# Blank matmuls in the first batch's attention, and the expert blocks' weight address read earlier, in a decoder layer on one core

**Profiler page.** One profiled execution on the slowest core, in us unless ns is written; L12 is line 12 of the kernel. 1 busy time (PEld: TensorE's weight loads), 2 busy tenths in 40 slices (PEclk: granted clock), 3 DMA queues, 4 the chain that ended last, 5 costly groups with the idle time before them and its releaser, 6 DMA issues.

```text
span 324.8 us, 8404 instructions
## 1 busy us (share of the span) xinstructions
PE 278.3 (86%) x2958; PEld 208.5 (64%) x2958; DVE 217.7 (67%) x585; ACT 178.9 (55%) x392; POOL 117.5 (36%) x168
## 2 busy tenths in 40 slices
PE   4573897899899999999999988599999999988781
PEld 4341755666667767767767756366767777977671
DVE  5503773664795895894895897627785555599984
ACT  1431747467767867858858856544445655431330
POOL 8431152032252253253153784500010000288772
PEclk9785799999999999999999997969999999999998
DMA  7538510088394393394370413211123121123211
GB/s 252 193 70 325 165 30 3 6 269 196 70 329 76 71 329 73 78 343 137 111 191 2 131 49 94 67 31 58 45 70 102 47 69 44 44 60 87 58 44 44
DMA packets 26556, 36.23 MB, mean 112 GB/s; under 512 B 3474, under 2 KB 22162, under 8 KB 26514
## 3 DMA queue, kind: packets, MB, share of 16 engines
q1 hardware_dynamic: 25106, 32.71, 34.3%
q0 software_dynamic: 1152, 2.75, 2.9%
q10 hardware_dynamic: 256, 0.23, 0.2%
HBM read 20.36 MB, written 10.67 MB: 96 GB/s over the span
## 4 chain that ended last, share of the span: by engine, by line
PE 44%; issue 21%; DVE 20%; POOL 9%; ACT 3%; DMA 1%; POOLq 0%; SPq 0%; DVEq 0%; ACTq 0%
DVE mx L1054 6%; PE pa L489 5%; PE ppv L611 4%; PE pu L588 4%; PE ps L624 4%; PE pu L719 3%; PE pa L561 2%; PE pa L509 2%; POOL grouped L1386 2%; DVE wex_l L1286 2%; PE pa L527 2%; PE pu L766 2%; PE pa L538 2%; PE pa L516 2%; PE pd L786 2%
## 5 line engine op out<-in xcount | busy, mean ns | idle before, releaser
L1054 DVE TENSOR_REDUCE mx<-pu 112x1 f32<-112x375 f32 x112 | 56.4, 540 | 7.4 <-PE pu L588 7.1
L882 ACT ACTIVATE pr<-ps 125x448 f32<-125x448 f32 x96 | 47.5, 543 | 9.3 <-PE ps L624 6.9
L588 PE MATMUL pu<-kp,qp 128*112 128x375 f16 x112 | 33.3, 346 | 6.7 <-DVE mx L1054 4.7
L624 PE MATMUL ps<-qp,kp 128*125 128x224 f16 x192 | 32.1, 280 | 1.0 <-ACT pr L882 0.7
L1326 POOL TENSOR_SCALAR kf<-kf 128x512 f32<-128x512 f32 x16 | 16.7, 1045 | 33.8 <-ACT kf L833 33.3
L624 PEld LDWEIGHTS ps<-qp,kp 128*125 128x125 f16 x192 | 20.8, 141 | 10.1 <-ACT pr L882 4.9
L588 PEld LDWEIGHTS pu<-kp,qp 128*112 128x112 f16 x112 | 13.6, 129 | 21.0 <-DVE mx L1054 14.9
L1374 POOL TENSOR_TENSOR hd_l<-hd,hd_h 128x224 f16<-128x224 f32 x16 | 10.3, 654 | 44.8 <-ACT hd_h L925 44.5
L611 PE MATMUL ppv<-pr,vx 125*17 125x112 f32 x768 | 26.1, 264 | 0.0
L1346 POOL TENSOR_TENSOR kc_l<-kc,kc_h 128x750 f16<-128x750 f32 x8 | 12.5, 1558 | 33.5 <-ACT kc_h L826 33.4
L489 PE MATMUL pa<-x_both_in,wqk 128*128 128x112 f32 x128 | 18.4, 306 | 4.4 <-DMA wqk<-in_w_q 4.4
(11 more groups left out here) (218 smaller groups left out, 713.1 us busy)
## 6 DMA issues: line engine op xcount, KB each, us to landing
wex<-in_w_experts SPq DMA_DIRECT2D x8, 768.0 KB, 6.9
grouped<-zero SPq DMA_DIRECT2D x9, 672.0 KB, 9.5
vx<-in_ctx_rows SPq DMA_DIRECT2D x8, 408.0 KB, 3.3
kc<-in_ctx_cols SPq DMA_DIRECT2D x8, 375.0 KB, 8.4
kp<-kc_h SPq DMA_DIRECT2D x64, 46.9 KB, 4.5
xb<-grouped SPq DMA_DIRECT2D x19, 112.0 KB, 2.0
grouped<-ys SPq DMA_DIRECT2D x19, 112.0 KB, 1.8
x_both_in<-in_x_both SPq DMA_DIRECT2D x8, 240.0 KB, 9.2
```

Of the source, the lines that this page charges most:

```text
L588: nc.tensor.matmul(max_banks(b)[h % 2][0:T, 0:S2], qp[:, p, h // 2, h % 2], kp[:, p, h // 2], start=True, stop=True).then_inc(max_mm.sem, 1)
L624: mm = nc.tensor.matmul(psc[u % 2][0:CH, n * 2 * T:(n + 1) * 2 * T], kp[:, p, 2 * q + n, c * CH:(c + 1) * CH], qp[:, p, 2 * q + n].rearran ...
L882: nc.scalar.activation(pr[:, u % NP], psc[u % 2][0:CH, 0:4 * T], ACT.Exp, scale=1.0 / 16.0).then_inc(p_ready.sem, 1)
L1054: nc.vector.tensor_reduce(mx[:, h:h + 1], max_banks(b)[h % 2][0:T, 0:S2], AX_X, ALU.max).then_inc(max_ready.sem, 1)
```

**Timings so far.**

| what | value |
|---|---|
| TensorE matmuls, share of the span | 86% |
| VectorE, ScalarE, GpSimd, share of the span | 67%, 55%, 36% |
| the first batch's A on TensorE | 4.41 to 31.60 us |
| TensorE idle ahead of its k features (L509) | 3.90 us, 9.28 to 13.16 |
| idle ahead of read, normalize, turn, output (L538, L547, L553, L561) | 0.71, 0.71, 0.81, 0.53 us |
| idle ahead of pack (L571) | 3.79 us |
| two up matmuls of an S block, 512 float16 columns each, at 216.99 us | next pair 0.43 us later |

**Computes.**

```python
def reference(x, ctx_1024, mask, ...):
    # 16 heads of 16; random-feature (linear) self attention
    q = feature_map(split(x @ Wq.T + bq), orf)
    k = feature_map(split(x @ Wk.T + bk), orf)
    v = split(x @ Wv.T + bv)
    buf = concat([einsum('nlm,nld->nmd', k, v), sum(k, axis=1)[..., None]], -1)
    out = einsum('nlm,nmd->nld', q, buf)
    attn = merge(out[..., :-1] / out[..., -1:]) @ Wo.T + bo
    x = layernorm(x + attn)
    # softmax attention over 375 context rows, masked
    x = layernorm(x + xattn(x, ctx_1024, mask) @ fc_w.T + fc_b)
    # 8 experts, the two best of each token, silu(a) * b, weighted sum
    x = layernorm(x + ffn(x, router_w, up_proj, down_proj))
    return x
```

**Change tried.** VectorE, not GpSimd, now fills the tile of zeros, and does so first; a semaphore of its own says that it is done. In the first batch alone, 49 matmuls of that tile (128 zero columns as weights, 512 float16 columns) are put ahead of the waits of seven steps, and write a PSUM bank that is not yet in use. In S, the address of a block's weights is read at the transposes of its rows, no longer at its up matmuls, and without the bounds.

```diff
@@ SyncE, before the first expert load
-            sp.wait_ge(presets, PRESETS)
+            sp.wait_ge(zero_ready, 1)
@@ TensorE
+            blank = zero[:].bitcast(F16)
+            def blanks(b, n):
+                for _ in range(n if b == 0 else 0):
+                    nc.tensor.matmul(psc[0][:], blank[:, 0:128], blank, start=True, stop=True)
             def a_qk(b, p):
                 first = b == 0
+                if first:
+                    pe.wait_ge(zero_ready, 1)
+                blanks(b, 10)
             def a_k_features(b, p):
+                blanks(b, 14)
             def a_read(b, p):
+                blanks(b, 3)
             def a_normalize(b, p):
+                blanks(b, 3)
             def a_turn(b, p):
+                blanks(b, 3)
             def a_output(b, p):
+                blanks(b, 2)
             def a_pack(b, p):
+                blanks(b, 14)
             def s_turn_x(j, p):
+                if j == 0:
+                    pe.wait_ge(table.sem, table.at(0))
+                where_weights[j] = pe.value_load(where[0:1, 1, j:j + 1])
                 pe.wait_ge(block_in[j % NX_S], 16 * (j // NX_S + 1))
             def s_up(j, p):
                 if j == 0:
                     pe.wait_ge(low_weights, E)
-                    pe.wait_ge(table.sem, table.at(0))
-                where_weights[j] = pe.value_load(where[0:1, 1, j:j + 1], min_val=0, max_val=(E - 1) * EW)
                 pe.wait_ge(xsl_ready.sem, xsl_ready.at(j))
@@ VectorE, ahead of its other presets
+            nc.vector.memset(zero[:], 0.0).then_inc(zero_ready, 1)
@@ GpSimd presets
-                    (zero[:], 0.0), (qs[:, :, 96:128], 0.0),
+                    (qs[:, :, 96:128], 0.0),
```

More of the change, by code:

```diff
@@ L295, in build @@
         tables_done = sem("tables_done")
-        zeroed = sem("zeroed")
+        zeroed, zero_ready = sem("zeroed"), sem("zero_ready")
         scattered = sem("scattered")
@@ L358, in build @@
         shift_row = sem("shift_row")
-        PRESETS, VECTOR_PRESETS = 11, 3
+        PRESETS, VECTOR_PRESETS = 10, 3
         def max_banks(b):
```

**After the run.** The edit cost 4.3% of the run time.

| | before | after |
|---|---|---|
| median time, us | 327.75 | 342.77 |
| ratio to before, 95% interval | | 1.0427 (1.0371 to 1.0482) |
| profiled execution, time / span, us | 326.48 / 324.8 | 342.82 / 341.2 |
| TensorE matmuls, busy us | 278.3 | 299.5 |
| first matmul of the first batch's pack, us | 30.66 | 28.30 |

A forecast was written before the change was run, and what follows sets the result against it. First-batch TensorE matmuls at clock 0.50 were taken to lie on the path. Gains of 4.5 us, blanks costing 0.2 at most and 0.5 from the address load made 4.8 us, nearly all kept: 323.3 us, range 320.8 to 326.5.

The forecast's parts named there:

- read earlier and unchecked, it may give 0.5 us: In S, the address load costs TensorE 0.8 us of waits in all; loading earlier without bounds may give 0.5 us.
- 4.5 had been counted: First batch's self attention through the next batch's q and k product: keeping the clock at 1.00 gains 4.5 us.
- The stated way to no gain: At 9.3 us the clock isn't up; 14 blanks take 6 us, end 2 us after the inputs are there: 327 us.
- which the prediction had put at nothing: Start of first batch: ten blanks delay or speed the first product; neither counts, VectorE being at the mask until 11.4 us.
- nearly all to reach the end: Behind the first batch TensorE is nearly always busy, so nearly all of the 4.8 us sum should reach the end.

**Why the prediction was wrong.**

**The outcome.** Forecast was a gain, from 327.97 to 323.3 us; measured were 342.77 us. The main cause is the missing bounds on the address load. With the address load alone read earlier and without its bounds, and no blanks, the kernel took 342.40 us, as much as with the whole change; with the whole change and the bounds put back it took 322.98 us. That this lies near the forecast is luck: the blanks, which should have given most of the gain, gave nothing measurable alone (327.21 us against 327.15), and the earlier load gave more than forecast. No run has the earlier, bounded load without the blanks.

**The step that failed: "read earlier and unchecked, it may give 0.5 us".** The prediction took the bounds for a check that is done once, at the load. They also act wherever the register is used. Left out at the load, a check is made at every weight slice that is addressed with it: the up and the down matmuls' lines have 114 asserts each (one for each of 6 matmuls in 19 blocks) that the kernel before doesn't have, and 76 register operations instead of 38, at medians of 96 and 105 ns instead of 46. All of this stands in the queue of the weight loads, ahead of the matmuls that need them. By these medians (18 ns for an assert, 32 for an address addition) a block's up matmuls cost 4 x 96 + 6 x 18 + 2 x 32 = 556 ns instead of 2 x 46 + 2 x 32 = 156, and its down matmuls 592 instead of 156. That makes an estimate of 0.84 us a block and 15.9 us for 19 blocks. Measured from the last batch's qs (GpSimd's step ahead of that batch's pack) to the end: 128.3 us in the kernel after, 113.3 with only the bounds put back, so 15.0 us. The runs don't part the asserts from the longer register operations.

The rows that the prediction read could not have told this. It took TensorE's waits of 0.8 us from 206 to 262 us for the whole price of the load; up to the end they are 1.2 us, and in the kernel after the same kind of wait ("issue") at the transposes and matmuls of the blocks is still only 1.9 us. Of the 15.0 us, 11.9 stand in the trace as busy time of TensorE (110.8 against 99.0 us with the bounds put back, from the last qs to the end) and the rest as idle time. One pair of up matmuls lasts 0.69 us in the kernel after (218.06 to 218.75), where one before took 0.43 (216.99 to 217.42).

**The place of the load: right in its sign, too small.** With the bounds kept, the load at the transposes shortened the stage to 113.3 us, from 115.8 with the same blanks and the load at the up matmuls. The traces thus give 2.5 us for a term that was put at 0.5 (2.1 to 3.5 against all five traces with the load at the up matmuls, whose stage takes 115.4 to 116.8). By the ratios of the timed runs, 0.999 and 0.9843, it is some 4.8 us, with intervals that allow 2.5; the rest is open.

**The first batch: right in mechanism, and in size where the clock stayed up.** The forecast was that blanks keep the clock up, which takes 2.0 us off the k features, 1.2 off the q features and 0.8 off the output product. The blanks held the granted clock at 1.00 through the first batch's attention. Its k features took 1.95 us instead of 3.73, the q features 1.87 instead of 2.72, the output product 1.09 instead of 1.65, and the next batch's q and k product 1.93 instead of 3.06. Behind that product TensorE was 4.2 us ahead (32.25 against 36.40 us), where 4.5 had been counted. But the clock didn't stay up in every execution: in the trace with the blanks alone it was 0.50 from 31 to 33 us, the same product took 3.56 us, and TensorE was 2.5 us ahead (33.86). The blanks cost next to nothing: 14 took 3.19 us in a gap of 3.8. The stated way to no gain, blanks at half the clock that hold up the features, did not happen; those features began at 13.55 instead of 13.16 us, because VectorE began its part 0.4 us later, which the prediction had put at nothing.

**The step that failed here: "nearly all to reach the end".** With the blanks alone the kernel took 327.21 us against 327.15 before (ratio 0.999, 0.9957 to 1.0023): nothing measurable reached it. In the traces, what TensorE wins, VectorE loses at the next step of its list. There it splits expert 0's weights into float16 halves, which ScalarE scales first, and neither can begin before their transfer has landed. In the changed kernel that was at 33.87 us; the chain shows the transfer issued at 26.89, behind twelve key transfers at some 0.6 us of the queue each, one of them 1.75. Before, it was issued at 25.35 us and landed 5.4 us later, the split began at 34.90, and VectorE had waited 0.5 us for it; with the change the split began at 35.41 after 3.9 us of waiting. So the transfer didn't just stay where it was: it came 3.1 us later. In all five traces with the blanks it was issued at 26.6 to 26.9 us, in the three without at 25.4. In the changed kernel 0.4 us of that stand already at the first key transfer (16.06 against 15.66 us), and the one of 1.75 us adds the rest; what held that one up is open. The prediction looked for waits on TensorE's side and forgot that an engine which comes earlier meets a transfer that does not, here one that came later still.

**And the clock fell after all.** TensorE stood idle for 5.5 us behind that split, and the granted clock, 1.00 up to 36 us, was 0.57 from 36 to 37 us and 0.50 at 39. The Trainium skill's page "TensorE: Matmul & The Clock Gate", section "Loop structure matters more than you think", says that matmuls run cold again where a long wait for a transfer stands between them; this trace agrees, with 5.5 us of idle time ahead of the stretch at 0.50. With 24 more blanks in that wait the clock stayed at 1.00 from 30 to 50 us, the second batch's qs came at 56.68 us instead of 59.87, and the kernel took 326.21 us (ratio 0.9961, 0.9927 to 0.9994). This interval overlaps that of the blanks alone (0.9957 to 1.0023), so a gain in time from the held clock isn't certain.

**What is not settled.** That the first split's wait is the only taker of the gain isn't shown. With both splits later in the list the blanks were worth 5.3 us (331.76 us without them, 326.50 with them), but that order cost some 5 us itself (331.76 against 326.68 before), and a new wait opened ahead of the second split; the clock differed too, 1.00 from 30 to 40 us with the blanks and 0.50 without. And the 4.8 us by which the trace of the changed kernel is late at the last batch's qs need be no price of the change: the trace of the kernel with only the address load changed, which has the same instructions as before up to that point, is late there by 3.4 us (211.48 against 208.11).

**What to carry to other kernels.**

In this kernel the bounds on a value read at run time were not only a check: they spared the checks at every slice that uses it. So keep them, and look at the register and assert instructions on the lines that use the value before calling a load cheap. Reading the value earlier, with its bounds, was a gain of its own. Before pricing a stage that is made faster, go through what the other engines do next in their lists, look for the first transfer there that does not come earlier too, and check whether the change delays its issue.

**What the runs showed of the hardware.**

The same instructions cost different time in different executions, by when the granted clock comes back. Between 30 and 40 us it averaged 0.71 in the trace of the kernel before and 0.50 in that of the kernel with only the address load changed, which has the same instructions up to the expert blocks; the second batch's qs came at 56.90 and 60.21 us. The five traces with the blanks have the same instructions up to the next batch's q and k product, which took 1.93 us in three of them and 3.20 and 3.56 us in the two where the clock had fallen before it ended. From the second batch's qs to the last batch's all eight traces take 151.2 to 151.7 us. So a difference of some 3 us between two traces in that first stretch says nothing of a change, and only the timed runs do.

A TensorE that is held up in the queue of its weight loads hardly looks idle: of the 15.0 us that the missing bounds cost in the expert blocks, 11.9 stand in the trace as busy time, and the waits listed at the blocks' matmuls are 1.9 us in all.
